# Splitting projected queries and keys: two pixel rows per matmul, four-row steps, low parts on GpSimd

## The diff under test

The image is loaded once, without the second copy. One matmul takes 128 columns that are two pixel rows, so that the rows lie on the lower and upper 64 partitions of the result, and a step is four pixel rows. ScalarE writes the high parts from each half of the partitions to where they belong, nine instructions a step. The low parts are formed by GpSimd, four subtractions a step in a chain of semaphores. VectorE keeps the biased copies, the first maxima and the values. The first maxima go two banks at a time, in `acc` and `s_max` by turns, and the values use `misc`.

```diff
-        x_ring = sb("x_ring", [P, 2, KT, ROWS, 2, W])
+        x_ring = sb("x_ring", [P, 2, KT, CHUNK])
...
+        def step_rows(t, c, st, r, lo):
+
+            return t[lo:lo + HALF, bass.ds((c * ROWS + 4 * st) * CH, 4 * CH)].rearrange(
+                "p (h r o) -> p r h o", h=2, r=2)[:, r]
...
-                    for kt in range(KT):
-                        for copy in range(2):
-                            sp.dma_start(x_ring[:, k, kt, :, copy], x[b, kt * P:(kt + 1) * P, bass.ts(
-                                2 * i + k, CHUNK)].rearrange("p (r w) -> p r w", w=W)).then_inc(x_landed[k], 16)
+                    sp.dma_start(x_ring[:, k], x[b].rearrange("(k p) n -> p k n", p=P)[
+                        :, :, bass.ts(2 * i + k, CHUNK)]).then_inc(x_landed[k], 16)
...
-                        pe.wait_ge(split_done, (b * CHUNKS + c + 1) * 4 + 1)
-                    for j in (2 * part, 2 * part + 1):
-                        pe.wait_ge(first_free, b * MAXCH + 8 * c + j + 1)
-                        nc.tensor.matmul(acc[:, j % 2], q1[:, bass.ts(j % QT, P)], kh[:, bass.ts(2 * c + j // QT, 512)],
-                                         start=True, stop=True).then_inc(first_scored, 1)
-
-                def project(i, k, following):
+                        pe.wait_ge(split_done, (b * CHUNKS + c) * 2 + 4)
+                    pe.wait_ge(first_free, (b * CHUNKS + c) * 4 + part + 1)
+                    for j in range(2):
+                        t, kc = (2 * part + j) % QT, 2 * c + part // 2
+                        last = nc.tensor.matmul((acc if part % 2 == 0 else s_max)[:, j], q1[:, t * P:(t + 1) * P],
+                                                kh[:, bass.ts(kc, 512)], start=True, stop=True)
+                    last.then_inc(first_scored, 1)
+
+                def project(i, k, following, first=False):
+
 
                     c = 2 * i + k
                     chunk = b * CHUNKS + c
-                    pe.wait_ge(x_landed[k], 64 * (b * (CHUNKS // 2) + i) + 64)
-                    for hh in range(ROWS // 2):
-
-                        if hh >= 2:
-                            pe.wait_ge(qk_biased, chunk * 4 + hh)
-                        else:
-                            pe.wait_ge(qk_biased, chunk * 4 + 1)
-                        for j in range(2):
-                            row = 2 * hh + j
+                    pe.wait_ge(x_landed[k], 16 * (b * (CHUNKS // 2) + i) + 16)
+                    for st in range(2):
+                        pe.wait_ge(qk_biased, chunk * 2 + st + 1)
+                        for pair_row in range(2):
+                            at = (2 * st + pair_row) * 2 * W
                             for kt in range(KT):
-
-                                xs = x_ring[:, k, kt, row].rearrange("p c w -> p (c w)")
-                                last = nc.tensor.matmul(sT[:, hh % 2, j * 2 * CH:(j + 1) * 2 * CH], xs,
-                                                        wqk_sb[:, kt], start=kt == 0, stop=kt == KT - 1)
+                                last = nc.tensor.matmul(sT[:, st, pair_row * 2 * CH:(pair_row + 1) * 2 * CH],
+                                                        x_ring[:, k, kt, at:at + 2 * W], wqk_sb[:, kt],
+                                                        start=kt == 0, stop=kt == KT - 1)
                         last.then_inc(qk_projected, 1)
-                        if following and hh:
-                            first_max(c - 1, hh - 1)
-                    if following:
-                        first_max(c - 1, 3)
+                        if following:
+                            first_max(c - 1, 2 * st)
+                            first_max(c - 1, 2 * st + 1)
 
                     pe.wait_ge(g_ready, chunk + 1)
+                    if first:
+                        pe.wait_ge(y_ready, b * GROUPS + 1)
                     for kt in range(KT):
-                        last = nc.tensor.matmul(s_max[:, 0], wg_sb[:, kt], x_ring[:, k, kt, :, 0], start=kt == 0,
+                        last = nc.tensor.matmul(misc[:], wg_sb[:, kt], x_ring[:, k, kt], start=kt == 0,
                                                 stop=kt == KT - 1)
                     last.then_inc(g_projected, 1)
 
-                project(0, 0, False)
+                project(0, 0, False, first=True)
...
-                    for hh in range(ROWS // 2):
-                        act.wait_ge(qk_biased, chunk * 4 + hh + 2)
-                        pr = proj[:, hh % 2]
-                        cols = bass.ds(c * ROWS * CH + hh * 2 * CH, 2 * CH)
-
-                        def two(t, lo=0, hi=P):
-                            return t[lo:hi, cols].rearrange("p (r o) -> p r o", r=2)
-                        nc.scalar.activation(two(q1), pr[:, :, 0:CH], ACT.Identity)
-                        nc.scalar.activation(two(kh), pr[:, :, CH:2 * CH], ACT.Identity)
-                        nc.scalar.activation(two(q2, 0, HALF), pr[0:HALF, :, 0:CH], ACT.Identity).then_inc(high_done, 1)
+                    for st in range(2):
+                        act.wait_ge(qk_biased, chunk * 2 + st + 3)
+                        for r in range(2):
+                            rows = slice(HALF * r, HALF * r + HALF)
+                            q, k = proj[rows, st, :, 0:CH], proj[rows, st, :, CH:2 * CH]
+                            nc.scalar.activation(step_rows(q1, c, st, r, 0), q, ACT.Identity)
+                            nc.scalar.activation(step_rows(q2, c, st, r, 0), q, ACT.Identity)
+                            if r == 1:
+                                nc.scalar.activation(step_rows(q1, c, st, r, HALF), q, ACT.Identity)
+                            nc.scalar.activation(step_rows(kh, c, st, r, 0), k, ACT.Identity)
+                            last = nc.scalar.activation(step_rows(kh, c, st, r, HALF), k, ACT.Identity)
+                        last.then_inc(high_done, 1)
                     act.wait_ge(g_projected, chunk + 3)
-                    nc.scalar.activation(g_sb[:, bass.ts(c, ROWS), 0:W], s_max[:, 0].rearrange("p (r w) -> p r w", w=W),
+                    nc.scalar.activation(g_sb[:, bass.ts(c, ROWS), 0:W], misc[:].rearrange("p (r w) -> p r w", w=W),
...
+            def split_low(b, c, st):
+
+                pool.wait_ge(high_done, (b * CHUNKS + c) * 2 + st + 1)
+                n = (b * CHUNKS + c) * 2 + st
+                for r in range(2):
+                    rows = slice(HALF * r, HALF * r + HALF)
+                    pool.wait_ge(low_split, 4 * n + 2 * r + 1)
+                    nc.gpsimd.tensor_tensor(step_rows(q1, c, st, r, HALF), proj[rows, st, :, 0:CH],
+                                            step_rows(q1, c, st, r, HALF * r), ALU.subtract).then_inc(low_split, 1)
+                    pool.wait_ge(low_split, 4 * n + 2 * r + 2)
+                    nc.gpsimd.tensor_tensor(step_rows(kl, c, st, r, 0), proj[rows, st, :, CH:2 * CH],
+                                            step_rows(kh, c, st, r, HALF * r), ALU.subtract).then_inc(low_split, 1)
+                pool.wait_ge(low_split, 4 * n + 5)
+                pool.sem_inc(split_done, 1)
...
+            pool.wait_ge(ones_ready, 3)
             with pool.Fori(0, B) as b:
+                with pool.Fori(0, CHUNKS) as c:
+                    for st in range(2):
+                        split_low(b, c, st)
...
-                    for j in (2 * part, 2 * part + 1):
-                        dve.wait_ge(first_scored, b * MAXCH + 8 * c + j + 1)
-                        nc.vector.tensor_reduce(first_flat[:, bass.ds(8 * c + j, 1)], acc[:, j % 2], X,
-                                                ALU.max).then_inc(first_free, 1)
+                    dve.wait_ge(first_scored, (b * CHUNKS + c) * 4 + part + 1)
+                    nc.vector.tensor_reduce(first_flat[:, bass.ds(8 * c + 2 * part, 2)], (acc if part % 2 == 0 else s_max)[:],
+                                            X, ALU.max).then_inc(first_free, 1)
 
                 def split(c, following):
                     chunk = b * CHUNKS + c
-
-                    def bias(hh):
-
-                        dve.wait_ge(split_done, chunk * 4 + (hh if hh >= 2 else 1))
-                        dve.wait_ge(qk_projected, chunk * 4 + hh + 1)
-                        nc.vector.tensor_tensor(proj[:, hh % 2], sT[:, hh % 2].rearrange("p (r o) -> p r o", r=2),
+                    for st in range(2):
+                        dve.wait_ge(split_done, chunk * 2 + st + 1)
+                        dve.wait_ge(qk_projected, chunk * 2 + st + 1)
+                        nc.vector.tensor_tensor(proj[:, st], sT[:, st].rearrange("p (r o) -> p r o", r=2),
                                                 bqk_sb[:].unsqueeze(1).to_broadcast([P, 2, 2 * CH]),
                                                 ALU.add).then_inc(qk_biased, 1)
-
-                    def low(hh):
-                        dve.wait_ge(high_done, chunk * 4 + hh + 1)
-                        cols = bass.ds(c * ROWS * CH + hh * 2 * CH, 2 * CH)
```

(41 more changed lines are left out.)

## The computation

```python
theta = conv1x1(inp, w_theta, b_theta)          # queries, 128 channels
phi   = conv1x1(inp, w_phi, b_phi)              # keys
g     = conv1x1(inp, w_g, b_g)                  # values
th = theta.reshape(B, 8192, 64)
ph = jnp.swapaxes(phi.reshape(B, 8192, 64), 1, 2)
attn = jax.nn.softmax(jnp.matmul(th, ph), axis=-1)
o = jnp.matmul(attn, g.reshape(B, 8192, 64)).reshape(B, 128, 64, 64)
x = conv1x1(o, w_out, b_out) + inp
# second layer (not touched): window attention, a 9x9 depthwise convolution, projection, MLP
```

## The kernel as it stood

| | |
|---|---|
| time, median of three (lowest to highest) | 3858.68 us (3858.64 to 3859.38) |
| the profiled execution's own time | 3862.53 us |
| its span | 3860.7 us |
| TensorE matmul busy | 3530.5 us, 91% |
| VectorE busy | 2550.2 us, 66% |
| ScalarE busy | 1790.9 us, 46% |
| GpSimd busy | 1918.3 us, 50% |
| biased copies (L562), first and last start | 16.7 us and 1310.8 us |

### Profiler output for the unedited kernel

How to read it: one execution, slowest core, us unless ns; L and a number is a source line. 1 busy time by engine, 2 the same in 40 slices (tenths; PEclk the granted TensorE clock), 3 DMA queues, 4 the chain that set the end, 5 groups by cost and what they waited for, 6 DMA issues and landing times. The chain is left out here.

```text
span 3860.7 us, 87411 instructions
## 1 busy us (share of the span) xinstructions
PE 3530.5 (91%) x31060; PEld 2102.8 (54%) x31424; DVE 2550.2 (66%) x3143; ACT 1790.9 (46%) x3118; POOL 1918.3 (50%) x2255
## 2 busy tenths in 40 slices
PE   6899999999998799999999997888885778899999
PEld 4455555555555455555555554555554778344444
DVE  6789999898975789999999984565552003222221
ACT  3455555555554355555555554444443220233332
POOL 1388888888883188888888885222221000000000
PEclk9899999999999899999999998888887889999999
DMA  3100000000001100000000004111114996000000
GB/s 84 36 7 11 5 11 5 11 5 11 6 13 37 36 7 6 11 5 11 5 11 5 11 7 91 45 42 48 48 43 109 202 209 170 27 33 33 33 27 22
DMA packets 313520, 148.42 MB, mean 38 GB/s; under 512 B 272320, under 2 KB 291392, under 8 KB 312384
## 3 DMA queue, kind: packets, MB, share of 16 engines
q1 hardware_dynamic: 306656, 121.05, 13.6%
q10 hardware_dynamic: 6752, 25.91, 2.7%
HBM read 113.36 MB, written 33.55 MB: 38 GB/s over the span
## 5 line engine op out<-in xcount | busy, mean ns | idle before, releaser
L434 POOL TENSOR_TENSOR p_low<-probs 128x384 bf16<-128x384 f32 x2048 | 1737.8, 871 | 581.9 <-ACT probs L346 575.9
L346 ACT ACTIVATE probs<-sT 128x512 f32<-128x512 f32 x2048 | 1112.7, 595 | 855.8 <-PE sT L200 854.4
L488 DVE TENSOR_REDUCE chunk_max<-s_max 128x1 f32<-128x1024 f32 x960 | 1169.2, 1218 | 183.6 <-PE s_max L190 176.0
L213 PE MATMUL acc<-g_sb,probs 128*128 128x129 bf16 x8192 | 873.1, 222 | 5.0 <-POOL p_low L434 4.4
L213 PEld LDWEIGHTS acc<-g_sb,probs 128*128 128x128 bf16 x8192 | 717.1, 97 | 232.4 <-issue 128.9
L215 PE MATMUL acc<-g_sb,p_low 128*128 128x65 bf16 x8192 | 833.2, 193 | 0.0
L200 PE MATMUL sT<-q,kl 128*128 (+1 forms) x2048 | 778.4, 380 | 18.9 <-issue 0.2
L494 DVE TENSOR_TENSOR p_low<-probs 128x256 bf16<-128x256 f32 x1024 | 754.8, 737 | 60.9 <-ACT probs L346 60.8
L215 PEld LDWEIGHTS acc<-g_sb,p_low 128*128 128x128 bf16 x8192 | 731.1, 98 | 11.3
L199 PE MATMUL sT<-q,kh 128*128 (+1 forms) x1698 | 646.2, 381 | 0.3
L190 PE MATMUL s_max<-kh,qm_staged 64*128 64x512 bf16 x1920 | 376.1, 389 | 13.3 <-DVE chunk_max L488 13.3
(11 more groups left out here) (105 smaller groups left out, 3220.0 us busy)
## 6 DMA issues: line engine op xcount, KB each, us to landing
band<-in_taps SPq DMA_DIRECT2D x128, 320.0 KB, 5.9
x_ring<-in_x SPq DMA_DIRECT2D x64, 256.0 KB, 3.8
conv_v_sb<-v_scratch ACTq DMA_DIRECT2D x16, 1024.0 KB, 18.7
x_res<-in_x SPq DMA_DIRECT2D x32, 256.0 KB, 2.8
x_scratch<-y SPq DMA_DIRECT2D x32, 256.0 KB, 2.2
window_x_in<-x_scratch SPq DMA_DIRECT2D x16, 512.0 KB, 3.7
v_scratch<-window_vt SPq DMA_DIRECT2D x512, 16.0 KB
o_scratch<-window_o_sb ACTq DMA_DIRECT2D x16, 512.0 KB, 2.9
```

What stands on the lines that cost most here:

```text
L213: nc.tensor.matmul(out, p_high[:, u % 4, cols], g_sb[:, 2 * u + k, :], start=u == 0 and k == 0 and t % 2 == 0, stop=False, skip_group_chec ...
L346: nc.scalar.activation(probs[:, u % 4, k * GROUP:(k + 1) * GROUP], sT[:, SCORE_BANK[j]], ACT.Exp).then_inc(exped, 1)
L434: last = nc.gpsimd.tensor_tensor(p_low[:, u % 4, cols], probs[:, u % 4, cols], p_high[:, u % 4, cols], ALU.subtract)
L488: nc.vector.tensor_reduce(chunk_max[:, p:p + 1], s_max[:].rearrange("p h n -> p (h n)"), X, ALU.max).then_inc(pair_free, 1)
```

## Timing with the edit

The kernel now needs 0.68% less time.

The changed kernel took 3834.30 us, the median of four runs from 3824.03 to 3839.34, against 3859.03 us before (3858.64 to 3860.50). The ratio is 0.9932, with a 95% interval from 0.9920 to 0.9944. The forecast was 3797 us with a range of 3776 to 3822 us: the direction held, but 24.7 us of the forecast 62 came, and the time lies above the range.

What follows compares the result with a forecast made beforehand. VectorE was taken to bound before the change, a four-engine cycle of 10.8 us per chunk after it. Seven chunks gaining 4.7 us, less a 2 us tail, over two batches gave 62 us: 3797 us, range 3776 to 3822.

Steps and rivals of the forecast that it cites:

- the forecast 62: Whole kernel: two batches, each gaining 33 us over seven chunks and giving back 2 us, 62 us in all.
- a step of 2.7 us: Query and key projection before the change: one two-row step on VectorE, with biased copy, two low parts and two single-bank maxima.
- the period, 15.5 us: Projection stage before the change: time per chunk over the whole stage, taken below 16.1 us because higher-clock stretches are shorter.
- The cycle as the new limit: Projection stage after the change: a cycle through four engines bounds instead of VectorE, 10.5 us summed, 10.8 us taken per chunk.
- The last stretch: End of the cycle before the next biased copy: 0.7 us on TensorE, then two VectorE reductions of 1.22 us each.
- the lower clock: TensorE idles inside the cycle and may run slower, so 10.8 us was taken instead of 10.5 us.
- ScalarE's term: ScalarE's part of the cycle: nine copies per step, started 0.31 us apart, 2.9 us.
- The strongest way to a slower kernel: GpSimd's chained subtractions cost 2.4 us each, not 0.75: cycle 17 us per chunk, about 3885 us; slower given 0.04.
- 4.7 us for each of seven chunks: Projection stage: gain per chunk from the shorter period, for seven chunks in each batch.
- 2 us lost in the tail of a batch: End of each batch's projection: the last split is exposed before the last maxima, giving back 2 us.

## Looking back

### Why the prediction was wrong

**What bounded before: right for the inner steps only.** The forecast had VectorE fill the stage with a step of 2.7 us. It filled the two inner steps of a chunk, but over the whole chunk it worked 11.47 of 16.10 us and otherwise waited, above all around the third projection, that of the values (start:end, length, busy time and instructions of TensorE matmul, weight load, VectorE, ScalarE and GpSimd, then clock, DMA share, GB/s; kernel before):

```profile
88.13:104.23 16.10, 12.38 (x43) 7.95 (x43) 11.47 (x21) 5.99 (x14) 0.00 (x0) 0.89 0.29 66
91.50:99.40 7.90, 4.18 (x17) 2.44 (x17) 7.73 (x16) 2.82 (x9) 0.00 (x0) 1.00 0.05 10
```

This did not hurt the sum, because the period, 15.5 us, was read from the trace whole; measured over the first batch it was 15.68. VectorE's busy time from 20 to 120 us fell from 74.75 to 47.10 us, and after the change it bounds no more.

**The cycle as the new limit: right; its sum: wrong.** The forecast was a cycle of a biased copy, ScalarE's copies, GpSimd's subtractions and the first maxima, 10.5 us, and it took 10.8. The cycle measured 13.56:

| term | forecast | measured |
|---|---|---|
| biased copy on VectorE | 0.69 us | 0.69 us |
| nine copies on ScalarE | 2.9 us | 3.46 us |
| four subtractions on GpSimd | 3.0 us | 3.20 us |
| from the split's release to the next biased copy | 3.14 us | 5.40 us |
| semaphores | 0.8 us | 0.81 us |

- The last stretch is the step that failed: it was mis-sized by 2.3 us. The forecast led it over the first maxima and two reductions on VectorE (0.7 + 2.44 us). At the full clock, in the run with unused matmuls, that path held: the biased copy came straight behind the second reduction, 3.02 us after the split, and the second step's projection had ended 0.25 us before. At the lower clock TensorE's own order, first maxima and then that projection, ended last and took 5.40 us. The forecast named the lower clock and allowed 0.3 us for it: the sign was seen and the size was not, because no stretch of the cycle was worked out at half rate.
- ScalarE's term was mis-sized by 0.56 us. Copies that follow each other with the same input and output partitions start 0.31 us apart, as before the change; where the partitions change they start 0.41 to 0.43 us apart, and five of nine do.
- GpSimd was judged well: 0.66 us for one subtraction of 64x256 and 0.18 us from one to the next, 0.84 us against an estimate of 0.75. The strongest way to a slower kernel, 2.4 us each, did not happen.

**From period to time.** Forecast were 4.7 us for each of seven chunks and 2 us lost in the tail of a batch. Measured were 15.68 - 13.37 = 2.31 us a chunk, 2.55 us lost in the first batch's tail, and 1.4 us in its first chunk (its values at 26.57 for 25.18 us), where nothing was forecast. Both projections together gained 26.8 us; the times differ by 24.7.

**Which part of the change paid.** Low parts returned to VectorE, all else as changed: 3815.68 us, so moving them to GpSimd cost 18.6 us in this order of work. First maxima returned to single banks: 3839.69 us, next to nothing, though TensorE's clock behind the split was 0.69 there in place of 0.50, so that two effects may offset each other. By elimination the gain lies in the four-row step without the second copy of the image: with the low parts on VectorE the kernel was 1.1% under the kernel before. That part was not run alone, so this is argued and not shown.

**What the gain could have been.** With order alone changed, so that TensorE projects both steps and VectorE biases both before the first maxima, the chunk took 10.68 us at full clock and the kernel 3802.92 us. There ScalarE's own order is the limit: twice nine copies (3.46 us each), its values (0.70), VectorE's values and biased copy (0.75 and 0.69) and a table load (1.28), 10.3 us and hand-overs. The forecast had not drawn this second ring; that its 10.8 us lay just above it is luck. With more edits on top (third projection ahead of the maxima, values behind the next bias, split released by halves, half of the table loads, copies reordered) it took 3768.42 us. Alone on top of the order, the split by halves gave 3793.92 us and the values' move 3800.20 us; the others were not run alone. One step stays open: with the order changed and the values moved, but nothing else, chunks of 9.42 us alternated with chunks of up to 13.34 us at clock 0.74, and the run meant to separate cause and result put its extra matmuls into the ring itself (3802.82 us, 10.92 us a chunk at clock 1.00).

### What to carry to other kernels

When work moves off the engine that fills a stage, draw the new cycle through all engines in their program order, and work out each TensorE stretch behind a wait at half the clock as well as at full: a wait of 3.7 us here doubled the time of the matmuls behind it, and they were in the cycle. Before adding engines to a chain, ask which instruction in an engine's order stands in it only because of where it was written; moving projections and biased copies ahead of the maxima gained 31 us without changing any work. An idle PSUM bank and a few unused matmuls are a quick test for clock loss, provided that they fit into a real wait.

### What the runs showed of the hardware

- ScalarE's copies of 64x256 take 0.40 us each. The next one starts 0.31 us after the last, before that has ended, where both use the same partitions, and 0.41 to 0.43 us after it where input or output moves to the other half. Reordering them so that three instead of five changes fall into a step brought nine copies from 3.46 to 3.24 us.
- In these kernels ScalarE loads its table at the head of each turn of its loop over chunks, although all instructions there use one function: 16 loads of 1.28 us for 16 chunks, and 8 where a turn holds two chunks. The duration agrees with the 1283 ns that the Trainium skill's page "ScalarE: Activation LUTs" gives, section "What ACT_TABLE_LOAD costs".
- GpSimd needs 0.66 us for a subtraction of 64x256 that takes VectorE 0.42 us, and VectorE's instructions did not slow down beside it: the biased copy took 686 ns with GpSimd at work and 683 ns without.
- The clock after a wait is not a matter of that wait's length alone: behind 2.29 us and 2.18 us, in neighbouring chunks of one execution, the first maxima ran at full and at half rate, and in the changed kernel they ran at full rate behind 3.96 us and at half rate behind 3.59 us.
